# Output matrices fetched early on SyncE and multiplied ahead of the time steps, a small first read by GpSimd, transposes by tile

**Trace summary.** One profiled execution on the slowest core, in us unless ns is written; L12 is line 12 of the kernel. 1 busy time (PEld: TensorE's weight loads), 2 busy tenths in 40 slices (PEclk: granted clock), 3 DMA queues, 4 the chain that ended last, 5 costly groups with the idle time before them and its releaser, 6 DMA issues.

```text
span 136.5 us, 2557 instructions; the slowest of 8 cores (135.9 to 136.5 us)
## 1 busy us (share of the span) xinstructions
PE 130.2 (95%) x704; PEld 108.3 (79%) x704; DVE 117.4 (86%) x277; ACT 94.8 (69%) x202; POOL 94.7 (69%) x130
## 2 busy tenths in 40 slices
PE   7899999999998999999999999999999999999990
PEld 5566869778996998788888888888888888888870
DVE  1882997979678599999999999999999999998652
ACT  0489866384976967878967967877697687755630
POOL 4577574539779400099999879879978979975460
PEclk9999999999999999999999999999999999999999
DMA  4699840403734620004533312430441200000002
GB/s 82 146 281 198 253 125 7 115 0 82 158 111 115 164 71 0 0 2 115 115 115 115 113 28 96 115 97 20 115 115 26 95 0 0 0 2 5 2 0 77
DMA packets 6078, 11.19 MB, mean 82 GB/s; under 512 B 1200, under 2 KB 2992, under 8 KB 6064
## 3 DMA queue, kind: packets, MB, share of 16 engines
q1 hardware_dynamic: 5072, 9.97, 27.7%
q10 hardware_dynamic: 992, 1.05, 2.5%
HBM read 10.76 MB, written 0.26 MB: 81 GB/s over the span
## 4 chain that ended last, share of the span: by engine, by line
PE 80%; DVE 11%; DMA 3%; ACT 3%; issue 1%; POOL 1%; DVEq 0%; ACTq 0%
PE bank L1012 13%; PE bank L1014 12%; PE bank L1013 12%; PE bank L1275 8%; PE bank L1269 8%; PE bank L1270 8%; PE bank L1023 4%; PE bank L1024 4%; DMA arena<-in_x 3%; DVE arena L776 3%; PE bank L1115 2%; PE bank L1106 1%; PE bank L1051 1%; ACT L574 1%; PE bank L1036 1%; PE bank L1088 1%
## 5 line engine op out<-in xcount | busy, mean ns | idle before, releaser
L397 POOL TENSOR_TENSOR w_lo<-w_stage,w_hi 128x384 fp32r<-128x384 f32 (+1 forms) x46 | 47.8, 1049 | 11.8 <-ACT w_hi L478 10.9
L445 POOL TENSOR_TENSOR h_lo<-arena,h_hi 128x208 fp32r<-128x208 f32 (+1 forms) x45 | 33.3, 754 | 16.4 <-DVE arena L887 12.2
L1012 PE MATMUL bank<-x_hi,w_lo 128*128 128x512 f32 (+1 forms) x114 | 40.7, 357 | 0.5 <-ACT arena L553 0.2
L1013 PE MATMUL bank<-x_hi,w_hi 128*128 128x512 f32 (+1 forms) x114 | 39.4, 346 | 0.0
L1014 PE MATMUL bank<-x_lo,w_hi 128*128 128x512 f32 (+1 forms) x114 | 39.4, 346 | 0.0
L620 ACT ACTIVATE h_hi<-arena 128x512 fp32r<-128x512 f32 x46 | 28.4, 630 | 11.6 <-DVE arena L967 10.7
L967 DVE TENSOR_TENSOR arena<-arena,bank 128x512 f32<-128x512 f32 x44 | 28.9, 676 | 0.2
L946 DVE TENSOR_TENSOR h_lo<-arena,h_hi 128x304 fp32r<-128x304 f32 (+1 forms) x39 | 26.6, 704 | 0.7 <-ACT h_hi L620 0.7
L1012 PEld LDWEIGHTS bank<-x_hi,w_lo 128*128 128x128 f32 x114 | 21.5, 189 | 4.3 <-issue 1.3
L612 ACT ACTIVATE arena<-bank 128x512 f32<-128x512 f32 x34 | 20.1, 590 | 6.9 <-PE bank L1014 6.7
L901 DVE TENSOR_TENSOR arena<-bank,arena 128x512 f32<-128x512 f32 x34 | 23.0, 680 | 1.6 <-PE bank L1014 1.6
(11 more groups left out here) (156 smaller groups left out, 158.7 us busy)
## 6 DMA issues: line engine op xcount, KB each, us to landing
w_stage<-in_wall SPq DMA_DIRECT2D x22, 384.0 KB, 3.3
arena<-in_wc SPq DMA_DIRECT2D x2, 192.0 KB, 6.9
arena<-in_wc ACTq DMA_DIRECT2D x1, 384.0 KB, 7.4
arena<-in_wc ACTq DMA_DIRECT2D x1, 256.0 KB, 6.5
w_stage<-in_wall SPq DMA_DIRECT2D x1, 224.0 KB, 4.6
arena<-in_x SPq DMA_DIRECT2D x1, 128.0 KB, 2.9
arena<-in_x ACTq DMA_DIRECT2D x1, 128.0 KB, 3.9
arena<-in_wc ACTq DMA_DIRECT2D x1, 128.0 KB, 6.1
```

The costliest lines, as they stand in the source:

```text
L397: pool.tensor_tensor(parts(w_lo[:, at], i), parts(staged(i), i), parts(w_hi[:, at].bitcast(F32), i), ALU.subtract).then_inc(wlo_ready, 1)
L445: pool.tensor_tensor(h_lo[q % NH][:, own], h[:, own], h_hi[q % NH][:, own].bitcast(F32), ALU.subtract).then_inc(lop_ready, 1)
L1012: pe.matmul(o, wk[1], hi, start=first, stop=False)
L1013: pe.matmul(o, wk[0], hi, start=False, stop=False)
```

**Old kernel.**

| what | value |
|---|---|
| time, median of 3 runs | 140.04 us (138.16 to 140.83) |
| the profiled execution: its own time | 138.23 us |
| its span on the slowest core | 136.5 us |
| spans of the 8 cores | 135.9 to 136.5 us |
| mean granted TensorE clock of the cores | 0.995 to 1.000 |
| TensorE busy | 95% |
| VectorE, ScalarE, GpSimd busy | 86%, 69%, 69% |
| chain that ended last | PE 80%, DVE 11%, DMA 3%, ACT 3% |

**Computes.**

```python
def _mamba2(u, in_w, conv_w, conv_b, dt_bias, A_log, D, gnorm_w, outp_w):
    zxbcdt = u @ in_w.T
    z, xBC, dt = ...                       # gate, convolution input, time steps
    xBC = silu(conv_b + sum(xp[:, k:k + l, :] * conv_w[:, k] for k in range(4)))
    dt = softplus(dt + dt_bias)
    # scan over l with decay exp(-dt * exp(A_log)), state 128, 2 heads of 64
    y = (y + xh * D) * silu(z)
    return rmsnorm(y, gnorm_w) @ outp_w.T  # outp_w: 64 x 128

xn = rmsnorm(layernorm(x), norm_w)         # x: 16 x 256 x 128
out = concat([mamba2(xn[..., :64], forward),
              flip(mamba2(flip(xn[..., 64:]), backward))]) @ op_w.T + op_b
y = layernorm(x) + out                     # the mixer's own residual
x = x + y
x = x + moe(layernorm(x))                  # 64 experts, 2 shared, top 8
```

**Modification.** The change has five parts. GpSimd's first instruction becomes a DMA that reads 16 elements of every eighth row of the projection weights (16 rows) into a scratch tile, and GpSimd waits for it ahead of its first product of taps. SyncE loads the output matrices in one transfer instead of two and issues it right behind the forward projection weights, ahead of the gate weights and the backward projection weights. Their product on TensorE is made ahead of the time steps instead of behind the first convolutions, in another bank for the forward direction (bank 1, which the time steps by token use too), so VectorE now waits for ScalarE's copy of it, and ScalarE for those time steps. `turned` waits for each tile of u by itself. One warming matmul fewer stands behind the second pair of transposes.

```diff
--- before.py
+++ after.py
@@ -60,7 +60,7 @@
 LOWS = (3, 1, 1, 6, 1, 4)
 EPS = 1e-5
 PICK = 32
-STAY_WARM = (1, 2)
+STAY_WARM = (1, 1)
 WARM = 11
 HALF_BANK = [(4, 7, 3, 6)[i % 4] for i in range(10)] + [(0, 1, 5, 3, 6, 4, 7)[i % 7] for i in range(14)]
 LOWEST = -3.0e38
@@ -161,7 +161,7 @@
         inw = cut(D, 3 * P)
         z_w = cut(P)
         tap_sb = cut(D, 6, P)
-        few = cut(2 * D * NHD)
+        few, touched = cut(2 * D * NHD), cut(16)
         mine = cut(D * NHD)
         wp = cut(D, 6, P)
         SK = L + KCONV - 1
@@ -206,7 +206,7 @@
 
         dtT_ps, decT_ps = bank[6][:, 0:L], bank[6][:, L:2 * L]
         dt_ps = bank[1][:, 0:L].rearrange("p (j n) -> p j n", j=JT)
-        mo_ps = (bank[0][:, L:L + C], bank[5][:, 0:C])
+        mo_ps = (bank[1][:, L:L + C], bank[5][:, 0:C])
         spread_ps = (bank[7], bank[6])
         x3_ps, logit_ps, rw_ps, x2_ps = (bank[2][:, L:2 * L], bank[5][:, 0:L]), bank[2], bank[2], bank[2]
 
@@ -221,9 +221,9 @@
         tap0_in, taps_in = sem("tap0_in"), [sem(f"taps_in{d}") for d in range(D)]
         w_in = [sem(f"w_in{i}") for i in range(NSTAGE)]
 
-        init_done, warm_ready, pads_ready, wp_ready, dtall_ready, mo_ready, mo_copied, gw_ready, y1_ready, eye_ready, pick_ready, wdt_ready, dechi_ready, mine_ready, steps_ready, less_ready = (
+        init_done, warm_ready, pads_ready, wp_ready, dtall_ready, mo_ready, mo_copied, gw_ready, y1_ready, eye_ready, pick_ready, wdt_ready, dechi_ready, mine_ready, steps_ready, less_ready, touched_in = (
             sem(n) for n in ("init_done", "warm_ready", "pads_ready", "wp_ready", "dtall_ready", "mo_ready", "mo_copied", "gw_ready", "y1_ready",
-                             "eye_ready", "pick_ready", "wdt_ready", "dechi_ready", "mine_ready", "steps_ready", "less_ready"))
+                             "eye_ready", "pick_ready", "wdt_ready", "dechi_ready", "mine_ready", "steps_ready", "less_ready", "touched_in"))
         whi_ready, wlo_ready = sem("whi_ready"), sem("wlo_ready")
         link_v, blank_ready = sem("link_v"), sem("blank_ready")
 
@@ -318,11 +318,10 @@
             sp.dma_start(cols, cols_d).then_inc(cols_in, 16)
             halves_of = [slice(d * HALF, d * HALF + HALF) for d in range(D)]
             sp.dma_start(inw[:, 0, :], wc_d[:, 0, P:TAPS_AT]).then_inc(inw_in[0], 16)
+            sp.dma_start(mo_sb[:, :, :], bass.AP(mo_d.tensor, 0, [[2 * P, D], [4 * P, HALF], [1, 2 * P]])).then_inc(mo_in, 16)
             for d in range(D):
                 sp.dma_start(z_w[halves_of[d], :], wc_d[halves_of[d], d, 0:P]).then_inc(z_in, 16)
             sp.dma_start(inw[:, 1, :], wc_d[:, 1, P:TAPS_AT]).then_inc(inw_in[1], 16)
-            for d in range(D):
-                sp.dma_start(mo_sb[halves_of[d], :, :], mo_d[:, 2 * d:2 * d + 2, :]).then_inc(mo_in, 16)
             sp.dma_start(gwt, gwt_d).then_inc(gwt_in, 16)
             sp.dma_start(rows[:, ROW_OPB:ROW_END], rows_d[:, ROW_OPB:ROW_END].partition_broadcast(P).rearrange("p a c -> p (a c)")).then_inc(rows_in, 16)
 
@@ -342,6 +341,7 @@
 
         @block.gpsimd
         def _(pool):
+            pool.dma_start(touched[0:16, :], wc_d[0:P:8, 0, P:P + 16]).then_inc(touched_in, 16)
             pool.memset(half_neg, -0.5).then_inc(init_done, 1)
             pool.memset(ones, 1.0).then_inc(init_done, 1)
             for s in range(S):
@@ -377,6 +377,7 @@
                 pool.tensor_tensor(wp[:, d, 2 * g:2 * g + 2, :], tap_sb[:, d, 2 * g:2 * g + 2, :],
                                    bc(inw[:, d, g * P:g * P + P], 1, 2), ALU.mult).then_inc(wp_ready, 1)
 
+            pool.wait_ge(touched_in, 16)
             pool.wait_ge(inw_in[0], 16)
             pool.wait_ge(tap0_in, 16)
             taps_of(0, 0)
@@ -527,6 +528,7 @@
             silus_xb(0)
             silus_cz(0)
             act.wait_ge(mo_ready, 1)
+            act.wait_ge(dt_ready, 1)
             for d in range(D):
                 act.activation(mo_w[:, d, :], mo_ps[d], ACT.Copy, scale=cols[:, GN[d]:GN[d] + 1]).then_inc(mo_copied, 1)
             high_parts(1)
@@ -787,6 +789,7 @@
             scan(0)
             scan(1)
             dve.wait_ge(dt_ready, 1)
+            dve.wait_ge(mo_copied, D)
             dve.tensor_copy(dt_all, dt_ps.rearrange("p j (d k) -> p j d k", d=D)[:, :, :, 0:S * NHD]).then_inc(dtall_ready, 1)
             weigh_x(0)
             mask(0)
@@ -985,8 +988,8 @@
             pe.wait_ge(eye_ready, 2)
 
             def turned(s):
-                pe.wait_ge(u_ready, s * JT + JT)
                 for j in range(JT):
+                    pe.wait_ge(u_ready, s * JT + j + 1)
                     ins = pe.transpose(uT_ps[s][:, j * P:j * P + P], u[:, s * JT + j, :], ident)
                 ins.then_inc(uT_ready, 1)
 
@@ -1001,6 +1004,13 @@
                                     start=s == 0, stop=s == S - 1)
                 if s == S - 1:
                     ins.then_inc(dtT_ready, 1)
+
+            def outputs_joined():
+                pe.wait_ge(mo_in, 16)
+                for d in range(D):
+                    part = here[d][0]
+                    ins = pe.matmul(mo_ps[d], mo_sb[part, 0, :], mo_sb[part, 1, :], start=True, stop=True)
+                ins.then_inc(mo_ready, 1)
 
             def steps_by_token():
                 pe.wait_ge(dtT_kept, 1)
@@ -1119,18 +1129,13 @@
             keep_warm(STAY_WARM[0])
             turned(1)
             keep_warm(STAY_WARM[1])
+            outputs_joined()
             time_steps(0)
             time_steps(1)
             conv(0, 0, xb_ps[0][:, 0:L])
             conv(0, 1, xb_ps[0][:, L:2 * L]).then_inc(xb_ready, 1)
             gates(0)
             proj_c(0)
-            pe.wait_ge(rstack_ready, S + 1)
-            pe.wait_ge(mo_in, D * 16)
-            for d in range(D):
-                part = here[d][0]
-                ins = pe.matmul(mo_ps[d], mo_sb[part, 0, :], mo_sb[part, 1, :], start=True, stop=True)
-            ins.then_inc(mo_ready, 1)
             spread(0)
             spread(1)
             steps_by_token()
```

**Estimate beforehand.** Bound by a chain from x's landing to TensorE's convolutions, not a busy engine. Two about equally weighted cases, -0.4 us (matrices landed) and +0.5 us (TensorE waits), put the sum between -0.5 and +0.5 us: 139.7 us, between 137.9 and 141.2.

**Effect.** Slower: a run takes 5.0% more time than it did.

The changed kernel takes 145.44 us in the median of 6 runs (the kernel before 140.12 us in 6). The ratio is 1.050, with a 95% interval of 1.046 to 1.054: 5% slower, about 7 us. The ratio compares undisturbed executions alone, which is why it is above the 1.038 of the two medians: the kernel before has two of six executions at 138.0 and 138.2 us and four at 140.0 to 140.8 us, and the changed kernel has five at 145.3 to 145.5 us and one at 160.93 us. The profiled execution has spans of 141.7 to 143.7 us, against 135.9 to 136.5 us, so the slowest core takes 7.2 us more.

A forecast was written before the change was run, and what follows sets the result against it.

The forecast's parts named there:

- Later TensorE has almost no gap, so a shift of the opening shifts the end by about as much: TensorE after the opening: works almost without a gap, so an opening shift moves the end by about as much.
- Taking the product from its old place gives back 0.42 us: Ahead of the decay spread: the output matrices' product leaves the chain, so the spread can start 0.42 us earlier.
- One warming matmul fewer (0.22 us) and x turned tile by tile (0.2 us) make room for the product ahead of the time steps: Opening: half of two warming matmuls' 0.44 us and about 0.2 us from tile-by-tile turning keep time steps at about 8.0 us.
- The matrices land about 0.5 us behind the projection weights, at 8.5 us, since 128 KB at 271 GB/s take that long: Output matrices' transfer, issued at about 2.2 us: without help lands at about 8.5 us, 0.5 us after weights at 8.06 us.
- The wait costs its own length: TensorE ahead of the time steps: waiting for the matrices starts them at about 8.9 us, +0.9 us; no clock term.
- +0.5 us: Case of matrices landing late, without help: +0.9 us wait less 0.42 us; about equal weight with the no-wait case.
- The stall at 3.3 to 5 us may be a first access to the weights that the small read takes away: Transfers after x: if first-access delay, an early read removes some and the wait vanishes, sum -0.4 us; about equal weight.
- Strongest way to slower: matrices 3 us later than hoped, 143 us, through GpSimd's read: GpSimd's read holds up queues or x, TensorE stands still ahead of time steps: 143 us; slower by over 2% 0.06.

**Why the kernel became slower, and why the prediction was wrong.**

**The main cause.** The output matrices, 128 KB, are fetched by one transfer whose source pattern has an outermost dimension of 2 (the narrow transfer). It takes 10.5 us from issue to landing on the slowest core (9.5 to 10.5 on all), and the product that needs it now stands ahead of the time steps, so TensorE stops for 5.3 us in the opening and runs the work behind the stop at half its clock. Together this costs the 7 us. With the same bytes, the same place in the queue and the same order of the work, but an outermost dimension of 128, the landing took 5.8 to 6.6 us and the loss fell from 5.0% to 2.2%; with TensorE kept busy through the short wait that was left, to 0.8%. Put alone into the kernel before, at the old place in the queue, the narrow transfer made that kernel 1.4% slower. No variant was faster than the kernel before.

**Why it is slow.** The records of the transfer's 128 packets of 1 KB give the lapse from the first packet's start to the last one's end, here on the slowest core of each kernel:

```
one transfer, outermost dimension 2,   changed kernel    5.25 us
one transfer, outermost dimension 2,   put in alone      4.37 us
two transfers of 64 rows,              kernel before     2.36 us
one transfer, outermost dimension 128                    3.06 us
```

Over the eight cores the four ranges are 4.8 to 5.9, 2.9 to 4.4, 1.0 to 2.7 and 2.1 to 3.5 us. The records do not name the engine that carried a packet, but they show how many packets of the matrices were under way at once. In the changed kernel there were never more than four, and more than two for only 3 to 7% of the lapse. With the outermost dimension of 128 (128 rows) there were up to 8 to 11, and more than two for 25 to 65% of it; with the two transfers of the kernel before there were up to 8 to 14. So few engines carried the narrow transfer. The layout in memory is not the reason: the kernel before reads the same layout, and the packets have 1 KB in all four. A packet takes 46 ns (median); by an estimate from that, 64 in a row, as on two engines, take 2.9 us, and 8 in a row 0.4 us. What fills the rest of the lapses, most likely packets of other transfers in between, was not taken apart. The longer lapse is also only about half of the lateness, 2.2 of 4.1 us on the slowest cores: the first packet started at 6.1 to 7.2 us in the changed kernel and at 5.0 to 5.4 us with 128 rows, from the same issue at 2.2 us, and what held it back stays open. The Trainium skill, page "DMA: Bandwidth & Descriptors", section "Why a DMA increments its semaphore by 16 and not by 1", says that the number of engines is the largest one up to 16 that divides the slowest dimension of both patterns; by that rule this one would use 2 and the others 16. The trace agrees with few engines against many, by the numbers of packets at once and the 5.25 us against 3.06.

**The backlog counts too.** With the product put back behind the first convolutions TensorE did not wait for the matrices at all, and the kernel was still 3.0% slower than before: the second half of the gate weights, issued behind the narrow transfer, landed 9.6 us after its issue, and TensorE waited 1.8 us for it. In the changed kernel the gate weights took 8.1 us (median of the two halves) from issue to landing instead of 5.7, and the router's weights 8.9 instead of 6.0, while 163 to 311 GB/s flowed. With the matrices in 128 rows at the same early place these two took 6.7 and 6.3 us. A third load, the row of constants, took 8.5 us in both, so not every late load is the narrow transfer's doing.

**The clock adds to the wait.** After the wait of 5.3 us TensorE's granted clock was 0.50 (1.2 GHz). The time steps took 1.90 us instead of 1.01, and the four convolution steps behind them 3.54 us instead of 1.92. Filling the wait with warming matmuls kept the clock at full with the landing as late as ever, and the time fell from 145.44 to 142.97 us. The opening adds up from the chains of waits of the slowest cores: time steps 5.57 us later (13.61 against 8.04), 2.51 us more at the lower clock (0.89 and 1.62), and 0.42 us less for the product that left its old place, 7.66 us together; the spread of the decays begins at 20.75 us instead of 13.09, which is 7.66 us, and the span is longer by 7.2 us. The Trainium skill, page "TensorE: Matmul & The Clock Gate", section "Part 1: The HAM clock gate", gives 1.2 GHz for the idle state and 2.4 GHz for the busy one; the granted shares of 0.50 and 1.00 agree with both levels.

**The prediction, step by step.**

- *Later TensorE has almost no gap, so a shift of the opening shifts the end by about as much.* It held: 7.66 us at the decay spread, 7.2 us in the span.
- *Taking the product from its old place gives back 0.42 us.* It held, as a term of the sum above.
- *One warming matmul fewer (0.22 us) and x turned tile by tile (0.2 us) make room for the product ahead of the time steps.* It held: with the product put back, TensorE began the time steps at 7.2 to 7.7 us on seven cores and at 8.3 us on one, against 7.5 to 8.2 us before, 0.5 us between the medians. Which of the two parts gave how much was not taken apart.
- *The matrices land about 0.5 us behind the projection weights, at 8.5 us, since 128 KB at 271 GB/s take that long.* **This is the step that failed.** It priced the transfer by the rate of all engines together and never looked at how its pattern spreads over them; they landed at 12.8 us. With 128 rows they landed at 8.0 to 8.9 us, so the estimate of 8.5 us was right for a transfer that uses the engines as its neighbours do. The diff shows the 2 in front.
- *The wait costs its own length.* This failed too: the prediction put the clock at nothing, and it was 2.51 us of the 7.66 us. Even with the landing at 8.0 to 8.9 us (the 128 rows), where the prediction put +0.5 us, the kernel took 3.1 us more (141.51 against 138.44): on two of eight cores the clock fell to half, and the slowest core sets the time. A core whose landing was 0.6 us later than another's ended 2.2 us later.
- *The stall at 3.3 to 5 us may be a first access to the weights that the small read takes away.* No run supports it. With the read, the transfers still fell to 26, 43 and 98 GB/s from 3.0 to 4.8 us. In the kernel with 128 rows, GpSimd's first product of taps began at 7.46 to 8.29 us with the read and at 7.14 to 7.89 us without. What the stall is stays open.
- *Strongest way to slower: matrices 3 us later than hoped, 143 us, through GpSimd's read.* The symptom was the right one, at 6% chance and outside the range, but by luck: the landing was 4.3 us later, and the cause was another, since the narrow transfer alone did it without the read.

What stays open is in part the last 0.8%, with the matrices in 128 rows and TensorE kept busy through the short wait. There the cores on which the product began at 8.1 us had spans of 136.1 us, as before the change, and those at 8.8 to 9.3 us had 136.9 to 137.4 us. This points at the landing, but no run removed it. It was not tried to move the matrices to another place in the queue, or to keep the two transfers of 64 rows at the early one.

**What to carry to other kernels.**

Read a transfer's pattern before its bytes: an outermost dimension of 2 made 128 KB land after 10 us instead of 6, and delayed the gate and router weights issued behind it. When a product is moved ahead of the main chain, its operand's landing must be early on every core, or the wait has to be filled, since a wait costs its own length and, on some cores, the clock on top. Merging two transfers into one saves issue time (1.86 us to 0.66 us on SyncE here), and is worth nothing if the merged one spreads worse.

**What the runs showed of the hardware that was not expected.**

- A wait of about 1 us can go with a fall of the clock, and its length alone does not decide: with the matrices fetched as 128 rows the weight load of the product waited 1.1 us on core 5, which was granted 0.55 in the next microsecond and 0.50 in the one after, while it waited 1.0 us on core 3, 1.5 us on core 0 and 1.6 us on core 6, and these three kept full clock behind it.
- A narrow transfer delays small ones behind it: 32 KB took 9.6 us from issue to landing behind it.
- A DMA issued by GpSimd as its first instruction held GpSimd's own work up: its memsets began at 2.03 us instead of 0.79, and the first reduction of VectorE that needs them at 3.18 us instead of 1.93. In the changed kernel none of it reached the chain of the slowest core, which waits for the matrices. With the matrices fetched as 128 rows and four more warming matmuls, the chain of a core that did not wait for them (span 136.1 us) begins with this DMA, 0.72 us long.
